# Natural head order in the first attention, last values in two halves, no warm-up matmuls inside the attention steps

**Profile.** The page is one execution under the profiler, slowest core; times in us unless marked ns, Lnnn a source line. Parts: engine busy times, 40 slices in busy tenths (PEclk is TensorE's granted clock), DMA queues, the critical chain, the costliest instruction groups (busy, mean ns, idle before and its releaser), DMA issues.

```text
span 183.4 us, 2811 instructions; the slowest of 8 cores (180.3 to 183.4 us)
## 1 busy us (share of the span) xinstructions
PE 166.9 (91%) x1120; PEld 97.8 (53%) x1120; DVE 72.7 (40%) x185; ACT 50.8 (28%) x103; POOL 29.3 (16%) x50
## 2 busy tenths in 40 slices
PE   7998979889987999999999999987798898999993
PEld 2485758447542244444355444452466577389882
DVE  6346454512527950211011102105175515554864
ACT  2231242255003000502202211287603453154000
POOL 4660000000100031000000000002999500100000
PEclk9999999999576999999999999999999999999998
DMA  7898999999500000999999999970000000000000
GB/s 145 230 308 291 284 379 339 305 329 329 214 4 0 4 0 4 275 300 298 323 345 298 356 325 327 342 297 5 5 0 0 4 0 4 0 0 5 0 29 29
DMA packets 4337, 30.88 MB, mean 168 GB/s; under 512 B 666, under 2 KB 932, under 8 KB 2148
## 3 DMA queue, kind: packets, MB, share of 16 engines
q1 hardware_dynamic: 4304, 30.69, 52.6%
q10 hardware_dynamic: 20, 0.01, 0.0%
HBM read 30.43 MB, written 0.26 MB: 167 GB/s over the span
## 4 chain that ended last, share of the span: by engine, by line
PE 70%; DVE 10%; DMA 8%; ACT 7%; issue 2%; SPq 1%; ACTq 0%; POOLq 0%; POOL 0%; DVEq 0%
PE ps L996 13%; PE ps L1089 10%; PE ps L713 7%; DMA wso_s<-in_ws_out 7%; PE ps L1020 5%; PE ps L699 5%; PE ps L720 4%; PE ps L815 4%; PE ps L802 3%; PE ps L861 3%; ACT probs L379 2%; PE ps L973 2%; PE ps L872 2%; PE ps L1007 2%; DVE top L599 2%
## 5 line engine op out<-in xcount | busy, mean ns | idle before, releaser
L699 PE MATMUL ps<-zerosb 128*128 128x512 bf16 x95 | 30.9, 456 | 3.6 <-DVE zerosb L523 1.0
L996 PE MATMUL ps<-gu_s,qk 128*64 128x512 f32 x128 | 30.5, 600 | 0.0
L379 ACT ACTIVATE probs<-ps 128x512 f32<-128x512 f32 (+1 forms) x32 | 15.5, 545 | 20.6 <-PE ps L720 20.6
L699 PEld LDWEIGHTS ps<-zerosb 128*128 128x128 bf16 x95 | 9.2, 113 | 19.2 <-issue 5.8
L623 DVE TENSOR_TENSOR probs<-probs,ps 128x512 f32<-128x512 f32 x8 | 5.5, 688 | 34.2 <-PE ps L996 32.7
L294 POOL TENSOR_SCALAR rs<-mv 128x2 f32<-128x2 f32 x4 | 0.8, 191 | 108.8 <-DVE mv L477 108.8
L1020 PE MATMUL ps<-wd_s,probs 128*64 128x256 f32 x128 | 15.2, 381 | 0.0
L996 PEld LDWEIGHTS ps<-gu_s,qk 128*64 128x64 f32 x128 | 8.3, 136 | 12.4 <-issue 11.7
L428 ACT ACTIVATE probs<-ps 128x512 f32<-128x512 f32 x8 | 4.8, 598 | 32.0 <-PE ps L996 32.0
L492 DVE TENSOR_REDUCE minus_max<-ps 128x4 f32<-128x1024 f32 x8 | 9.7, 1225 | 9.1 <-PE ps L713 9.1
L1020 PEld LDWEIGHTS ps<-wd_s,probs 128*64 128x64 f32 x128 | 8.9, 137 | 6.7 <-issue 3.1
(11 more groups left out here) (197 smaller groups left out, 251.3 us busy)
## 6 DMA issues: line engine op xcount, KB each, us to landing
gu_s<-in_gate_up SPq DMA_DIRECT2D x8, 2048.0 KB, 17.1
wd_s<-in_down SPq DMA_DIRECT2D x8, 1024.0 KB, 19.2
w_s<-in_w SPq DMA_DIRECT2D x1, 2048.0 KB, 14.2
wsi_s<-in_ws_in SPq DMA_DIRECT2D x1, 512.0 KB, 10.2
w_s<-in_w1s SPq DMA_DIRECT2D x1, 512.0 KB, 10.7
xs<-in_x SPq DMA_DIRECT2D x1, 256.0 KB, 3.2
wk_s<-in_wk SPq DMA_DIRECT2D x1, 256.0 KB, 4.2
ctxT_s<-in_ctxT SPq DMA_DIRECT2D x1, 256.0 KB, 5.5
```

The lines of the kernel that those rows point to most:

```text
L379: act.activation(probs[g % 2][:, h, 0:width], bank(B_BANKS[m])[:, 0:width], ACT.Exp).then_inc(a["p_ok"], 1)
L699: pe.matmul(bank(b).rearrange("p (a b) -> p a b", a=4), zerosb[:], bcast(zerosb[:], 1, 4), start=True, stop=True, skip_group_check=True)
L996: last = pe.matmul(bank(banks[j % 2])[64 * e:64 * e + 64, :], xin[:, d, 2 * pair + e, :], gu_s[j % GU_SLOTS][:, w, e, d, :], start=(d == 0 ...
```

**Old kernel.**

| | us |
|---|---|
| median of 3 runs | 183.95 (182.51 to 184.57) |
| the profiled execution, its own time | 185.15 |
| its span, slowest core | 183.4 (cores: 180.3 to 183.4) |
| TensorE matmul busy | 166.9 (91%) |
| VectorE busy | 72.7 (40%) |
| ScalarE busy | 50.8 (28%) |
| GpSimd busy | 29.3 (16%) |
| matmuls of `keep_warm`, 95 of them | 30.9 |

**Computes.**

```python
# per core: x [256, 256], ctx [256, 256]; 16 heads of width 16; all float32
x = x + tanh(g_xattn[0]) * cross_attention(norm(x), ctx, mask, Wq, bq, Wk, bk, Wv, bv)
x = x + tanh(g_ffn[0])   * expert_choice_ffn(norm(x))     # 8 experts, each takes its top 64 tokens
x = x + tanh(g_xattn[1]) * causal_attention(norm(x), ctx, ctx)
x = x + tanh(g_ffn[1])   * (shared_swiglu + routed_ffn)   # top 2 of 8 gates, one shared hidden layer

def attention(q, k, v):                 # per head
    scores = q @ k.T / sqrt(16)         # first: + mask over keys; second: causal
    p = softmax(scores, axis=-1)
    return p @ v
```

**Patch.** In the first attention the by-key heads are taken in natural order; the second keeps the old order. In both, the last group's values are computed like the others, with the values as the stationary operand, in two halves of two heads, then copied and turned. The calls of `keep_warm` inside the steps go (5 matmuls in the first attention, 11 in the second); those in the norms stay, and now first wait for the last copy of values.

```diff
-B_HEADS = (2, 3, 0, 1, 6, 7, 4, 5, 8, 9, 10, 11, 12, 13, 14, 15)
+B_HEADS = (tuple(range(NH)), (2, 3, 0, 1, 6, 7, 4, 5, 8, 9, 10, 11, 12, 13, 14, 15))
...
                     if m in VALUES_COPIED:
                         take_values(layer, VALUES_COPIED.index(m))
+                take_values(layer, NG - 1)
...
-            dve.wait_ge(A[0]["o_ps"], NG)
+            dve.wait_ge(A[0]["pv_ps"], NG)
...
-                n = B_HEADS[m]
+                n = B_HEADS[layer][m]
...
-            def values(layer, g):
+            def values(layer, g, heads=(0, 1, 2, 3)):
...
-                pe.wait_ge(a["p_ok"], GH * (g + 1))
+                pe.wait_ge(a["p_ok"], GH * g + heads[-1] + 1)
...
                 for t in range(TT):
                     lo = layer * t * P
-                    for hh in range(GH):
+                    for hh in heads:
                         last = pe.matmul(bank(VM)[32 * hh:32 * hh + 32, lo:S], v_aug[layer][:, t, GH * g + hh, :],
...
-                last.then_inc(a["pv_ps"], 1)
-
-            def values_by_query(layer, h):
...
+                if heads[-1] == GH - 1:
+                    last.then_inc(a["pv_ps"], 1)
...
-                scores(layer, (6,), (4, 5), 2)
-                scores(layer, (7,), (6, 7), 2)
+                scores(layer, (6,), (4, 5))
+                scores(layer, (7,), (6, 7))
...
                 values(layer, 2)
-                for h in range(GH - 1):
-                    values_by_query(layer, h)
+                values(layer, 3, (0, 1))
                 turn_output(layer, 2)
-                values_by_query(layer, GH - 1)
+                values(layer, 3, (2, 3))
+                turn_output(layer, 3)
...
-            scores(0, (4,), (2, 3), 1)
+            scores(0, (4,), (2, 3))
             turn_maxima(0, 1)
-            scores(0, (5,), (4, 5), 2)
+            scores(0, (5,), (4, 5))
...
-            scores(0, (7,), (8, 9), 2)
+            scores(0, (7,), (8, 9))
...
             def warm_through_norm(layer, i):
 
+                pe.wait_ge(A[layer]["ot_ok"], NG)
                 keep_warm(WARM, VM)
...
-            keep_warm(4, 6)
             scores(1, (2,), ())
...
-            scores(1, (4,), (0, 1), 1)
-            scores(1, (5,), (2, 3), 2)
+            scores(1, (4,), (0, 1))
+            scores(1, (5,), (2, 3))
```

**Effect.** The edit cost 4.4% of the run time.

The changed kernel takes 191.84 us (median of 4 runs, 190.87 to 192.33) against 183.59 us before: a ratio of 1.044, 95% interval 1.040 to 1.049. It is 8.2 us slower where 3.8 us faster was forecast.

A forecast was written before the change was run, and what follows sets the result against it. The first attention was taken as a TensorE chain broken by short VectorE and ScalarE waits; 2.6 (order) + 0.7 (tail) + 0.5 (norm clock), about 3.8 us off 183.59, gave 180.2 us, range 178.2 to 182.9.

The forecast's parts named there:

- fill waits that other engines end: Warm-up matmuls taken out of both attentions: said to cost nothing on the chain, except 0.3 us in the second attention.
- the sum: Whole kernel: 2.6 us for order, 0.7 for the first attention's tail, 0.5 for the norm's clock, about 3.8 us gained.
- The strongest way to the other side: Attentions or last feed-forward's start: TensorE at half clock without fillers, 5 us lost, about 185.5 us; slower had 0.06.
- The order's gain: First attention's four mixed steps: natural order puts their heads on four different partition groups, 2.6 us gained.
- The tail: End of both attentions, values in halves: last output 0.7 us earlier in the first, nothing to 0.3 us lost in the second.
- the norm: Norm after the first attention: with halves the clock's fall may come later, worth 0 to 1.3 us, say 0.5.
- move along: Weights' transfers: they start when the first experts free their slots, so they shift with the gain; no size given.

**Why the prediction was wrong.**

**The main cause.** The warm-up matmuls inside the attention steps kept TensorE at its 2.4 GHz level, and without them it fell to 1.2 GHz on most cores, in stretches where it is on the chain. Taking the 11 of the second attention out of the old kernel, and nothing else, costs 7.0 us (183.56 to 190.55 us); putting them back into the changed kernel returns 7.2 us (191.84 to 184.61 us). The trace shows a granted clock of 0.50 from 135 to 150 us on five of eight cores, and two cores of one execution, one fallen and one not, differ by 7.4 us in the same instructions of that attention.

**The step that failed.** The prediction held that the removed warm-up matmuls "fill waits that other engines end", so that their removal costs nothing and gives 0.3 us. They do fill waits: with and without the four ahead of the second attention's third score step, the work behind them starts when VectorE's maxima are done. But the wait was not the only thing they filled. In the trace before, the granted clock was 1.00 through both attentions with them in place, and with them out it was 0.50 from 135 to 150 us on five of eight cores. No row of the kernel before showed these attentions without fillers, so that the clock would stay was an assumption: the sum put its fall at nothing, and the chances left 6% for slower. Nor does the removal save anything where the clock holds: from the first score step of the second attention to the last products those cores of the old kernel take 31.6 us without the 11 and 31.5 us with them.

**The clock's fall was named but mispriced.** The strongest way to the other side was TensorE at half clock inside the attentions or at the start of the last feed-forward, at 185.5 us and with 6% for slower. That mechanism is what happened. Its size was taken as some 5 us at half clock; in fact the second attention stays down from about 132 to 152 us, which costs 7.4 us, the first loses about 4 us (its five fillers back: 184.61 to 180.65 us), and on the two slowest cores of the profile the last products ended at 0.81 and took 19.2 instead of 17.5 us. The Trainium skill, page "TensorE: Matmul & The Clock Gate", section "What's actually happening", says that the throttled state is the default and that activity releases it; the traces agree in the direction, as less activity brought 0.50 at 135 to 150 us on five of eight cores. They also show that a core can stay at 0.50 with 12.16 us busy in these 15 us. That sentence should have moved the chances, since removing activity was a part of the change.

**Why no execution escapes.** A fall happens on some cores and not on others: in four executions of the changed kernel 24 of 32 cores took over 185 us, and the others 177.3 to 183.4 us. The time is the slowest core's, so one fallen core is enough. The old kernel without the 11 shows it best: in its profile three of eight cores fell, and all five of its executions took 189.9 to 191.0 us.

**The order's gain was right.** Natural order in the first attention puts the four heads of a mixed step on four different groups of 32 partitions. It was priced at 2.6 us; alone, with all fillers in place, it brings the turn of the tokens in the norm 2.6 us forward and the kernel from 183.56 to 181.61 us, a step taking 1.1 us instead of 1.6 to the record that VectorE waits for. The Trainium skill, same page, section "Part 3: Packing small matmuls — row/col tiling", says that matmuls on different row groups run concurrently; the pairs of records that start within 0.01 to 0.04 us of each other in the new steps, and 0.4 to 0.5 us apart in the old ones, agree. In the changed kernel as it stands this gain is lost on the spot: the mixed step at 26.68 us takes 2.0 us, at a granted clock of 0.66 between 25 and 30 us.

**The tail was mis-sized, the norm was right in kind.** With the last values in halves, the last output of the first attention was to come 0.7 us earlier. On cores at the same clock it comes 0.1 us later (26.9 us after the first mixed step, 26.8 before): the two passes take 1.06 us each where 0.9 was reckoned, and the copy and the turn behind them take the rest. In the second attention, where nothing to 0.3 us was to be lost, 0.3 to 0.4 us are. The clock's fall in the norm was to come later or not at all, worth 0 to 1.3 us, say 0.5. With the halves TensorE is at 1.00 from 46 to 50 us on all eight cores, where six of eight had 0.50 to 0.65 before, and the turn of the tokens gains 0.3 to 1.9 us on those six. With natural order, halves and all fillers the tokens turn 27.2 us after the first mixed step, where it was 31.7 us on the slowest core before; of these 4.5 us the order gives 2.6 and the clock in the norm the rest.

**The sum misses even so.** The version with natural order, halves and all fillers takes 180.65 us: 2.9 us gained, not 3.8. The order reached the end with 1.95 us of its 2.6, the halves with 1.0 us instead of 0.7 + 0.5. Where the rest of the order's gain went is not settled. One part of what is left is a transfer: the prediction said that the weights' transfers start when the first experts free their slots and "move along". They do start earlier (110.33 us instead of 113.15 us), but on two of eight cores one of them is still what the second attention waits for. The chain of core 0 there:

```profile
110.33 10.44 DMA wso_s<-in_ws_out
120.79 2.19 ACT w_hi L450 x4
...
126.08 0.61 PE ps L725 x8
```

Core 3 of the same execution waits for no transfer, turns its tokens at the same time within 0.03 us and starts this attention at 125.48 us, 0.6 us earlier. The kernel before has such a chain on four of its eight cores, and on its slowest core the wait was longer: 77.9 us from the turn of the tokens to this attention, beside 76.7 us on a core that does not wait. So this limit was already at hand and did not grow. No core of the changed kernel shows it.

**What to carry to other kernels.**

Before matmuls of zeros are taken out because they lie in a wait, ask what clock the stage has without them: a profile with a granted clock of 1.00 says nothing on that, and one run without them does. The busy share does not show the fall; compare record counts at equal busy time, and compare cores of one execution. And bundle nothing with such a removal: order and halves were worth 2.9 us (183.56 to 180.65 us), and under the 11 us that the missing fillers cost (180.65 to 191.84 us) they looked like a loss. Compare cores at the same clock, too: against a fallen core the halves seemed to bring the norm forward by themselves, against an unfallen one they do not.

**What was not expected of the hardware.**

- In the second attention the fall came soon after a wait of 1.24 us, on a TensorE that shows as busy otherwise: core 0 has 4.88 us busy in the 5 us from 130 on, and stays at 0.50 for the next 15 us with 12.16 us busy. Work at the lower level did not lift it for some 20 us. Core 2 with the same idle times stayed at 1.00, so the same instructions meet either outcome.
- With gaps of 0.7 us left in the mixed steps of the second attention but the four fillers at its start in place, no core of the profile fell there. Only the four were tried alone, not the other seven, so whether their place or their number decides is not shown.
- Cores 0 and 1 of the changed kernel ran the last products at 0.81 from 175 us on, while core 3 on the same die was still working at 1.00. The Trainium skill, page "TensorE: Matmul & The Clock Gate", section "Seeing it yourself", describes a limiter that takes a whole die to 13/16, which is 0.81, under dense matmuls on three or more cores. The number agrees, the whole die does not. What chose these two cores was not tried.
